# Top-2 router front end interleaved with the linear attention's output tiles

## The edit

All work of the top-2 layer up to the logits goes into the linear attention's pipeline, tile by tile. What is taken out of `top2_layer`: the seven parameter loads, the parameters' turn and copies, `layer_norm_rows` with its 16 ACT rows, the turns, the 16 evacuations at L2030, the logits' products, 16 + 8 `keep_clock` products, the stores to `out` and `rows`, and the logits' bias addition. What is put into `linear_attention`:

- the seven loads at the head of SP's queue; the parameters' turn in step 2 on PE (`turn_params`, into the bank `AT`), its copy on ACT in step 2, and on POOL in step 4 (`columns`) the copies into `par` and the router's columns multiplied by the norm's gain (`wr`) and bias (`wb`); in step 8 a product with ones that sums `wb` over the partitions (`router_bias`, into the bank `DN0`), which DVE adds to the router's bias at the end of its step 8 (`rbw`). `dense` waits for that;
- for each tile t, in the step that `tiles_at` gives (two tiles per step in steps 17 to 22, one in steps 23 to 26), `measure_z` on DVE (statistics of `x_sb`) and `root_z` on ACT; one step later `normalise` on DVE (reciprocal, then the rows), `turn_z` on PE, `move_z` on ACT (a plain copy); two steps later `logits` on PE. The double norm is folded into one root (`scale=1.0 + EPS_Z`, `bias=EPS_Z * EPS_Z`);
- `dense` goes from the end of step i to the head of step i + 1. `END` grows from 27 to 29 steps, and steps 24 to 28 begin with two `keep_clock` products each;
- at the end SP's queue gets the eight stores, and DVE the addition of the router bias to all logits, before the barrier.

The diff, cut to the linear attention's side:

```diff
+        ZT, LG = [TX[:, 0:D], UB[1][:, 0:D]], UB[0][:, 0:NT * E1].rearrange("p (t e) -> p t e", e=E1)
         LAG = 8
-        END = NT + LAG + 3
+        END = NT + LAG + 5
+
+        def tiles_at(i):
+
+            return [t for t in range(NT) if max(t + LAG + 3, NT + 1 + t // 2) == i]
...
             @block.sync
             def _(e):
+                e.dma_start(raw[R_B1:R_G, :], a["L1_ffn_b1"].rearrange("e (j i) -> (e j) i", i=P)).then_inc(s_raw, 16)
...
+                store_rows(e, out.rearrange("b s d -> (b s) d"), x_sb, s_x2, K["s_kept"])
+                store_rows(e, K["rows"], z, s_zz, K["s_kept"])
...
                 for i in range(END):
+                    if i == 4:
+                        columns()
...
                 def dense(t):
                     e.wait_ge(s_oe, t + 1)
                     wait(e, s_dn, t - 1)
+                    e.wait_ge(s_rb, 1)
...
+                def turn_z(t):
+                    e.wait_ge(s_zz, t + 1)
+                    wait(e, s_ze, t - 1)
+                    for k in range(2):
+                        i = e.transpose(ZT[t % 2][:, P * k:P * k + P], z[:, t, P * k:P * k + P], K["identf"][:])
+                    i.then_inc(s_zt, 1)
+
+                def logits(t):
+                    e.wait_ge(s_ze, t + 1)
+                    for k in range(2):
+                        i = e.matmul(LG[:, t, :], zT[:, t % 4, k, :], wr[:, k, :], start=(k == 0), stop=(k == 1))
+                    i.then_inc(s_lg, 1)
+
                 key_values(0)
                 for i in range(END):
+                    if i >= NT + LAG:
+                        keep_clock(e, QT[:], K, 2)
+                    if 0 <= i - LAG - 1 < NT:
+                        dense(i - LAG - 1)
                     if 0 <= i - 1 < NT:
                         turn_x(i - 1)
...
-                    if 0 <= i - LAG < NT:
-                        dense(i - LAG)
+                    if i == 2:
+                        turn_params()
+                    if i == 8:
+                        router_bias()
                     if i + 1 < B:
                         key_values(i + 1)
+                    for t in tiles_at(i - 2):
+                        logits(t)
+                    for t in tiles_at(i - 1):
+                        turn_z(t)
...
+                def root_z(t):
+                    e.wait_ge(s_ds, 2 * t + 2)
+                    e.activation(rd[:, t], mvd[:, t, 1:2], ACT.Sqrt, bias=eps[:, 2:3], scale=1.0 + EPS_Z).then_inc(s_rz, 1)
+
+                def move_z(t):
+                    e.wait_ge(s_zt, t + 1)
+                    wait(e, s_lg, t - 3)
+                    e.activation(zT[:, t % 4].rearrange("p k t -> p (k t)"), ZT[t % 2], ACT.Copy).then_inc(s_ze, 1)
...
+                    for t in tiles_at(i - 1):
+                        move_z(t)
+                    for t in tiles_at(i):
+                        root_z(t)
...
+                def measure_z(t):
+                    e.wait_ge(s_x2, t + 1)
+                    e.bn_stats(std[:, t, :], x_sb[:, t, :]).then_inc(s_ds, 1)
+                    e.wait_ge(s_ds, 2 * t + 1)
+                    e.bn_aggr(mvd[:, t, :], std[:, t, :]).then_inc(s_ds, 1)
+
+                def normalise(t):
+                    e.wait_ge(s_rz, t + 1)
+                    e.reciprocal(rd[:, t], rd[:, t]).then_inc(s_zi, 1)
+                    e.wait_ge(s_zi, t + 1)
+                    e.tensor_scalar(z[:, t, :], x_sb[:, t, :], mvd[:, t, 0:1], rd[:, t], ALU.subtract, ALU.mult).then_inc(s_zz, 1)
...
+                    for t in tiles_at(i - 1):
+                        normalise(t)
...
+                    if i == 8:
+                        e.wait_ge(s_raw, 16 * 7)
+                        e.wait_ge(s_rbm, 1)
+                        e.tensor_tensor(rbw[:], DNB[0][:, 0:E1], rb[:], ALU.add).then_inc(s_rb, 1)
+                    for t in tiles_at(i):
+                        measure_z(t)
+                e.wait_ge(s_lg, NT)
+                e.wait_ge(s_rb, 1)
+                e.tensor_tensor(top["lg"][:], LG, rbw[:].unsqueeze(1).to_broadcast([P, NT, E1]), ALU.add).then_inc(s_lge, 1)
```

More of the change, by code:

```diff
@@ L1542, with linear_attention @@
 VSLOTS = 17
-def linear_attention(nc, sem, a, K):
+N_COL = NJ + 4
+R_B1, R_G, R_B, R_W, R_RG, R_RB, R_END = 0, 64, 80, 96, 112, 114, 116
+EPS_Z = 1e-5
+def linear_attention(nc, sem, a, K, out):
     x_sb, gates, lin = K["x"], K["gates"], K["lin"]
@@ L1611, in _ @@
                 c(e.memset(eps[:, 1:2], EPS_LN))
-                assert c.count == 7
+                c(e.memset(eps[:, 2:3], EPS_Z * EPS_Z))
+                c(e.memset(onesq[:], 1.0))
+                assert c.count == 9
                 d = Chain(e, s_db)
@@ L1966, in _ @@
                 def _(e):
-                    def logits(u):
-                        e.wait_ge(s_te, u + 1)
-                        for t in range(2):
-                            for k in range(2):
-                                i = e.matmul(Lv[:, 2 * u + t, :], xT[:, u % 4, t, k, :], colT[:, R_W + k:R_RG:2], start=(k == 0), stop=(k == 1))
-                        i.then_inc(s_l, 1)
-                    e.wait_ge(s_par, 16 * 7)
-                    e.transpose(G[:, 0:R_END], raw[:], K["identf"][0:R_END, 0:R_END]).then_inc(s_cl, 1)
-                    e.wait_ge(s_cl, 2)
-                    keep_clock(e, C[:], K, 16)
-                    for u in range(NT // 2):
-                        e.wait_ge(s_ln, 2 * u + 2)
-                        wait(e, s_te, u - 3)
-                        keep_clock(e, C[:], K, 1)
-                        for t in range(2):
-                            for k in range(2):
-                                i = e.transpose(T[u % 4][:, t, k, :], z[:, 2 * u + t, P * k:P * k + P], K["identf"][:])
-                        i.then_inc(s_t, 1)
-                        if u >= 2:
-                            logits(u - 2)
-                    logits(NT // 2 - 2)
-                    logits(NT // 2 - 1)
                     keep_clock(e, C[:], K, 20)
@@ L2001, in _ @@
                     e.transpose(G[0:2 * NT, 0:P], gcat[:].rearrange("p o t -> p (o t)"), K["identf"][:]).then_inc(s_gc, 1)
-                    keep_clock(e, T[0][:].rearrange("p a b t -> p (a b t)"), K, 12)
+                    keep_clock(e, F[:], K, 12)
                 @block.scalar
                 def _(e):
-                    e.wait_ge(s_cl, 1)
-                    e.activation(colT[:], G[:, 0:R_END], ACT.Copy).then_inc(s_cl, 1)
-                    e.wait_ge(s_cl, 2)
-                    for t in range(NT):
-                        ln_act(e, t, z)
                     e.wait_ge(s_r2, AT_DIFF)
@@ L2155, in program @@
         K["ln_b"] = layer_norm_rows(sem, "b_ln", K["x"], tmp)
-        K["ln_d"] = layer_norm_rows(sem, "d_ln", K["x"], tmp, twice=True), rows
+        K["z"] = rows
+        K["top"] = {"par": sb("top_par", [P, E1, N_COL], F32), "lg": sb("top_lg", [P, NT, E1], F32)}
+        K["s_kept"] = sem("s_kept")
         with expert_weights(nc, sem, "w0_", K, 4):
```

105 lines of the change are left out of this document (57 added, 48 removed).

## What the kernel has to compute

```python
q_prime = relu(layernorm(q @ wq, gamma, beta)) + EPS_K       # q = layernorm(x)
att = einsum('bhnd,bhde,bhn->bhne', q_prime, kv, z)
out = layernorm(att.reshape(bsz, -1, 256) @ dense_w + dense_b)
x = x + tanh(g_xattn[1]) * out

h = layernorm(x)                                             # then the top-2 layer
normed = layernorm(h, rn_g, rn_b)
logits = einsum('bld,ed->ble', normed, router_w) + router_b
top_w, top_idx = top_k(logits, 2)
for e in range(8):
    y = layernorm(h, ln_g[e], ln_b[e])
    y = gelu(einsum('bld,di->bli', y, w1[e]) + b1[e])
    out = out + combine[..., e:e + 1] * (einsum('bli,id->bld', y, w2[e]) + b2[e])
x = x + tanh(g_ffn[1]) * out
```

## Baseline

| | us |
|---|---|
| median of 3 runs (827.98 to 832.87) | 830.73 |
| the profiled execution's own time | 837.92 |
| its span, first to last instruction | 836.2 |
| last `finish` of the linear attention ends | 475.0 |
| router bias added (L2040) starts | 500.1 |
| first product of the expert tiles (L976) starts | 533.3 |

### One profiled run, no edit

One profiled execution on the slowest core, in us unless ns is written; L12 is line 12 of the kernel. 1 busy time (PEld: TensorE's weight loads), 2 busy tenths in 40 slices (PEclk: granted clock), 3 DMA queues, 4 the chain that ended last, 5 costly groups with the idle time before them and its releaser, 6 DMA issues. The chain is left out here.

```text
span 836.2 us, 16571 instructions
## 1 busy us (share of the span) xinstructions
PE 729.7 (87%) x5332; PEld 599.7 (72%) x5339; DVE 380.1 (45%) x1107; ACT 317.5 (38%) x838; POOL 344.1 (41%) x452
## 2 busy tenths in 40 slices
PE   5778999998789999986897496589999999999995
PEld 2446666665547999975664263389999999999994
DVE  3457777776455655416885478112212221222211
ACT  4324666666413433322564140132333332333331
POOL 5232433332215654432366421524555544544432
PEclk9968999999989999998999587989999999999998
DMA  5874666655497899703444054325644352254311
GB/s 142 215 141 89 128 124 124 123 116 140 157 351 204 291 376 342 260 22 102 63 70 70 11 194 159 114 77 157 202 108 107 59 144 54 55 152 110 94 23 13
DMA packets 146834, 114.61 MB, mean 137 GB/s; under 512 B 50465, under 2 KB 138188, under 8 KB 146762
## 3 DMA queue, kind: packets, MB, share of 16 engines
q1 hardware_dynamic: 136490, 100.59, 44.1%
q0 software_dynamic: 10272, 13.13, 7.7%
HBM read 153.02 MB, written 24.40 MB: 212 GB/s over the span
## 5 line engine op out<-in xcount | busy, mean ns | idle before, releaser
L1010 ACT ACTIVATE e_hT<-e_HP,e_col 128x128 f32<-128x128 f32 x312 | 89.3, 369 | 191.8 <-PE e_HP L976 187.2
L976 PE MATMUL e_HP<-e_rT,w_up 128*128 128x128 f32 x1248 | 147.2, 277 | 9.1 <-DVE e_rT L1022 8.3
L976 PEld LDWEIGHTS e_HP<-e_rT,w_up 128*128 128x128 f32 x1248 | 146.7, 193 | 11.5 <-DVE e_rT L1022 8.5
L988 PE MATMUL e_Y<-w_down,e_hT 128*128 128x256 f32 x624 | 141.0, 379 | 0.0
L988 PEld LDWEIGHTS e_Y<-w_down,e_hT 128*128 128x128 f32 x624 | 115.6, 190 | 14.2
L1065 POOL DMA_INDIRECT out<-e_yo,d_table x39 | 62.9, 1614 | 135.0 <-DVE e_yo L1035 119.6
L423 DVE TENSOR_REDUCE a_nm<-S 128x2 f32<-128x512 f32 x128 | 83.4, 683 | 44.2 <-PE S L490 43.7
L1022 DVE TENSOR_SCALAR e_rT<-e_T,e_col 128x128 f32<-128x128 f32 x78 | 28.4, 406 | 127.0 <-PE e_T L965 109.8
L327 ACT ACTIVATE a_pexp<-S 128x1024 f32<-128x1024 f32 x64 | 64.8, 1017 | 30.9 <-PE S L508 30.3
L1032 DVE TENSOR_TENSOR e_yo<-e_Y,e_b2b 128x256 f32<-128x256 f32 x39 | 16.6, 425 | 109.6 <-PE e_Y L988 109.6
L796 PEld LDWEIGHTS e_HP<-e_rT,w_up 128*128 128x128 f32 x512 | 59.5, 192 | 3.1 <-DVE e_rT L849 1.6
(11 more groups left out here) (325 smaller groups left out, 1213.6 us busy)
## 6 DMA issues: line engine op xcount, KB each, us to landing
w_up<-L_ffn_w_in SPq DMA_DIRECT2D x39, 1024.0 KB
w_down<-L_ffn_w_in SPq DMA_DIRECT2D x39, 1024.0 KB
w_up<-L_ffn_W_in SPq DMA_DIRECT2D x16, 1024.0 KB
w_down<-L_ffn_W_in SPq DMA_DIRECT2D x16, 1024.0 KB
e_b2b<-L_ffn_b_in SPq DMA_DIRECT2D x55, 128.0 KB
scr<-a_parts SPq DMA_DIRECT2D x51, 128.0 KB
a_q<-scr SPq DMA_DIRECT2D x17, 192.0 KB
a_k<-scr SPq DMA_DIRECT2D x17, 192.0 KB
```

What stands on the lines that cost most here:

```text
L976: i = e.matmul(HP[r][:, j, :], w1[:, n % WR, k, P * j:P * j + P], rT[:, r, k, :], start=(k == 0), stop=(k == 1))
L988: i = e.matmul(Y[r][:, 0:D], hT[:, r, j, :], w2[:, n % WR, j, :], start=(j == 0), stop=(j == NJ - 1))
L1010: i = e.activation(hT[:, r, j, :], HP[r][:, j, :], ACT.Gelu, bias=col[:, n % 4, j:j + 1])
```

## On the chip

| | before | after |
|---|---|---|
| median of 4 runs each, us | 831.00 (827.98 to 832.87) | 819.25 (816.56 to 822.04) |
| the profiled execution's own time | 837.92 | 816.56 |
| its span | 836.2 | 814.9 |

What follows compares the result with a forecast made beforehand. Bound: the 25.4 us chain from last `finish` to first maximum. 25.4 - 4.9 - 1.35 - 0.4 + 1.25 - 0.2 - 1.0 - 1.2 = 17.6 saved, 830.73 to 813.1 us; range 808 to 824.5.

Steps and rivals of the forecast that it cites:

- The 1.2: Steps 24 to 28: allowance for the clock, between 2.4 us longer if the level falls at step 24 and 0.
- the 4.9: Behind the last `finish`: last two tiles serially, in ScalarE's queue order, through router products and bias addition, 4.9 us.
- steps 18 to 23: Two-tile steps, `dense(8)` to `dense(15)`: 26.7 us against 26.25 before, only +0.4 if the clock stays up.
- the main case's own bounds: Whole kernel: 10.5 to 20.6 us saved around 17.6, with run-to-run spread 808 to 822; chance 0.78.
- SP's 1.6: Stores at the end: issues at 1.30 each would hold the barrier 1.6 us longer; 0 was taken.
- the 2.7 behind the barrier: Counts behind the clock-keeping products: 2.7 us later at the low level, 0.85 earlier at the high; 0 taken.
- The clock rival: Clock falls at 456 as before, pair steps PE-bound at 6.0 us: 6.9 saved, 823.8; chance 0.09.
- The front: Pipeline's first half to `dense(8)`: parameter turn 0.15 and `dense(0)` waiting for the router bias 0.85, +1.0 us.
- the short case: Between the first two expert tiles: DVE's unexplained 11.63 us wait vanishes, 802 to 806; chance 0.03.
- the prediction's third sign of being wrong: Behind the first maximum: forecast wrong if the distance to the end is not as before within 3 us.
- The no-gain rival: Pair steps wait in chain, some 2 us more in each of ten steps: nothing gained, 831; chance 0.02.
- The slower rival: Clock falls in the pipeline's first half, from step 9 on some 2.5 us more per step: 851; chance 0.03.

Runs made afterwards that it cites:

- k1: The change without the clock-keeping pairs heading steps 24 to 28, with three such products in each step from 20 on; ratio to before 0.9855.
- k13: The same file as k1, word for word, on another chip; median 814.37 us, ratio to before 0.9856.
- k10: The change with three clock-keeping products in every step from 17 on, instead of pairs in steps 24 to 28; median 810.98 us, ratio to before 0.9793.
- k3: The change without the ten clock-keeping products of steps 24 to 28; median 817.37 us.
- k9: The change with ScalarE's root of the variance queued ahead of the copy of the turned rows; median 816.79 us.
- k7: The change with k1's products, k9's swap, and the router bias with its addition in step 7; median 2.9 us under the change's.
- k5: The kernel before, with four clock-keeping products ahead of each `dense` from step 20 on; median 2.0 us under before.
- k2: The change with `dense` back at the end of its old step, ahead of router products and turns; median 826.96 us, ratio to before 1.0024.
- k0: The change as it is, run once more in the second session; ratio to before 0.9866.
- k11: k10 with the root ahead of the copy in ScalarE's queue and the router bias one step earlier; median 819.13 us.

## Looking back

### Why the prediction was right, and where it was wrong

**Where the time is won** was right. The last `finish` to the first maximum went from 25.4 to 7.9. Forecast were 4.9 + 1.2 to the end of the bias addition, measured 6.3, and 1.35 from there, measured 1.62. The 1.2 stood half way between the two levels. In the tail the low one came, but at `dense(15)` the level was high; by k1 and k13 the low tail costs 0.7 (7.9 against 7.2). The rest is the 4.9, which k1 took 5.5 for at the high level, with three products a step.

**The failing step** is the one on steps 18 to 23, "So only +0.4, if the clock stays up", with the argument that PE would be some 90% busy there as from 410 to 440. It cost 7.1. The sum under the condition was good to 1.0: k10 and k1 ran `dense(8)` to `dense(15)` in 27.2, 27.7 with the change's clock-keeping pair, against 26.7. The condition did not hold, and the argument for it failed twice. The 90% did not come at the high level: PE was busy 53% and 78% just before the two falls, and 83% in the first three pair steps of k3, which ran at 1.00 (9.87 of 11.91). And once the level was low, a full PE did not bring it back at once: the records show PE busy 13.58 of the 13.66 from 457.46 to 471.12 with the granted clock at 0.50 throughout. Part of that busy time is the low level's own product, since TensorE's instructions are longer there (5.5 a step against 3.5). The Trainium skill ("TensorE: Matmul & The Clock Gate", Part 1) has activity lift the level; here it stayed down under a full PE and rose only at 471.1. So a share of busy time worked out beforehand as a mean over steps was no ground for 813 over 824.

**That 819.25 lies within the main case's own bounds** is in part luck. They allowed 1.6 more in the pair steps, and 6.7 came; the sum stayed inside because SP's 1.6 and the 2.7 behind the barrier did not come (0 and 0.8).

**The clock rival** had the right mechanism and a chance of 0.09. It put the low pair step at 6.0, measured 5.53, and let four such steps follow the fall; there were two full ones and two in part. It gave 823.8; the median is 819.25, a little more than half way to it from the forecast. The profile of before had the low level from 456 on, and steps up to 17 as they are now; that was reason for a chance near that of the main case.

**The tail's order** was put down to ScalarE's queue alone. k9 shows that TensorE's queue sets the same pace. The size was right all the same, since the copy, the turn and the products lie in both.

**The front** was right: +1.0 forecast, +1.1 measured, and k7 takes 0.9 of it away by moving the bias, as the step said. **The last tile** gained 1.3 for 1.05: the 1.25 of the clock, which k5 shows alone as 1.3, without the 0.2 for `normalise`. **SP** at 0 was right: the timeline has its last four issues from 479.74 for 4.32, over by 484.1, 4.8 behind the last `finish` where 3.9 was put, and the bias addition ends at 485.6.

**`normalise`** was costed by another row operation at 0.29; with two columns as operands it takes 0.41:

```profile
L1946 DVE TENSOR_SCALAR rows_sb<-x_sb,c_mvd,c_rd x16: 411/414/826, 447.5 to 482.6; 128x256 f32<-128x256 f32 x16
```

It makes a pair of them 1.1 instead of 0.94 and is hidden wherever PE sets the step. At the high level 3.56 met 3.55 because `dense` until its statistics took 1.49 for 1.60: two errors that cancel. POOL's second product of `scaled` did not change beside it, against the earlier trace rows:

```profile
L1665 POOL TENSOR_TENSOR c_dn<-c_dn,c_bet x16: 721/726/926, 415.0 to 478.1; 128x256 f32<-128x256 f32 x16
```

The rule on the shared port that was weighed there (the Trainium skill, "GPSIMD Engine Reference", Specifications) would have made the last tile's products 0.2 longer each; they took 0.72 both. The two engines do meet there, but it is VectorE's operation that is longer:

```profile
478.09 0.72 POOL L1665 TENSOR_TENSOR c_dn<-c_dn,c_bet 128x256 f32<-128x256 f32 x1
478.13 0.83 DVE L1946 TENSOR_SCALAR rows_sb<-x_sb,c_mvd,c_rd 128x256 f32<-128x256 f32 x1
```

This `normalise` took 0.83 in place of 0.41 and ended 0.15 behind POOL's product. The one at 447.99, beside the product of 447.80, took 0.69 and also ended 0.15 behind it, and so did all 25 that took over 0.44 in the twelve traces with this operation. It cost nothing here, since `finish`, the next in VectorE's queue, waits for that product too.

**Behind the barrier** 0 was taken and +0.8 measured, inside the bound of 2.7 and for the reason given: the clock-keeping products ran at the low level and the counts stood behind them. In k1 and k13, where that stretch began high, the first expert product comes 32.5 behind the first maximum, and 32.9 before.

**The expert tiles' wait** vanished in the profile, which was the short case with 802 to 806. With it the prediction's third sign of being wrong came true: the first maximum to the end took 327.7 where it was 335.8, 8.2 less and not within 3. Of the thirteen traces taken since, twelve have 4.9 and k2 has 6.5, k5 with the old layer among the twelve. So it most likely belongs to the one execution that was profiled before, 837.92, and not to the medians; no second trace of the unchanged kernel before was taken to show it. The forecast was right to take the saving off the median and not off the profiled time.

The no-gain rival was right in its mechanism for a kernel that was not the one predicted: k2 is it. The slower rival did not occur: the level fell only behind `dense(9)`.

### What to carry to other kernels

Work that is moved into the gaps of a pipeline is free only at the clock level the estimate was made for: price every moved step at both levels, and when the stretch was at the low level before, give that case the weight of the main one until a trace shows otherwise. Look at each step's own busy share on the way in, not at a mean over steps. When an operation is put into another engine's queue ahead of an old one, look at what the old one feeds: the shift of `dense` by one step is what made this change pay. Compare distances inside the stage, since the unchanged code in front of it moved by more than most of the edits.

### What was not expected of the hardware

Behind the stage's start the level of TensorE's clock came out alike in two executions of the change (after and k0, to 0.1 us), though their means, 0.955 and 0.944, differ, so that the difference lies in front of the stage. Yet it moved with edits that hardly touch TensorE's load (k3, k9), and between k1 and k13, the same file, of which k13 fell in step 18 and k1 did not; the low level in front of `dense(0)` lasted longer in k1, and `dense(0)` came 2.0 later. What decides where it falls was not found. Three clock-keeping products a step went with the high level through steps 20 to 23 in four traces (k1, k13, k10, k11), and in k7 it fell there once more, for 3.4 us.

The records show an engine busy 99% at half the clock for 13.7 us. Whoever reads only busy shares sees a full engine and not that half of its time is the clock.
